# Twelve more bf16 matmuls of constants per expert, into the PSUM bank of the turned x

**Profile.** How to read it: one execution, slowest core, us unless ns; L and a number is a source line. 1 busy time by engine, 2 the same in 40 slices (tenths; PEclk the granted TensorE clock), 3 DMA queues, 4 the chain that set the end, 5 groups by cost and what they waited for, 6 DMA issues and landing times. The chain is left out here.

```text
span 5139.0 us, 86937 instructions
## 1 busy us (share of the span) xinstructions
PE 4527.8 (88%) x25280; PEld 2589.0 (50%) x25280; DVE 2757.1 (54%) x5552; ACT 2429.0 (47%) x3873; POOL 2041.5 (40%) x1276
## 2 busy tenths in 40 slices
PE   7747999999999999487799999999699999999799
PEld 3324555555555555354333333333456566655587
DVE  8757777777777777454444544544333343333100
ACT  2226898888889888222244444444222222222000
POOL 6539999999999999221000000000100000000021
PEclk9878999999999999798677777777799999999655
DMA  4542222222222212376323333332310111100352
GB/s 138 173 154 73 76 68 76 65 72 68 78 74 64 69 41 66 99 221 186 86 77 83 87 82 81 85 84 74 89 38 29 32 38 35 38 25 14 98 134 57
DMA packets 438967, 413.97 MB, mean 81 GB/s; under 512 B 236979, under 2 KB 343629, under 8 KB 435818
## 3 DMA queue, kind: packets, MB, share of 16 engines
q1 hardware_dynamic: 432202, 396.63, 27.2%
q0 software_dynamic: 6688, 16.41, 1.3%
HBM read 276.51 MB, written 136.05 MB: 80 GB/s over the span
## 5 line engine op out<-in xcount | busy, mean ns | idle before, releaser
L335 DVE CUSTOM_DVE_ANT_0 first_negated<-first_ps_scores,first_masks 128x1024 f32<-128x1024 f32 x768 | 934.7, 1222 | 379.0 <-PE first_ps_scores L248 223.3
L387 ACT ACTIVATE first_probs<-first_negated,first_row_min 128x1024 f32<-128x1024 f32 x768 | 905.5, 1179 | 155.2 <-DVE first_row_min L335 155.1
L260 PE MATMUL first_ps_probs_t<-first_ident,first_probs 128*128 128x128 f32 x6144 | 827.2, 278 | 109.8 <-ACT first_probs L387 57.6
L1626 DVE CUSTOM_DVE_ANT_0 pd_negated<-pd_ps_scores,pd_masks 128x128 f32<-128x128 f32 (+7 forms) x768 | 559.1, 756 | 603.1 <-PE pd_ps_scores L1526 597.9
L260 PEld LDWEIGHTS first_ps_probs_t<-first_ident,first_probs 128*128 128x128 f32 x6144 | 695.8, 142 | 363.0 <-issue 198.0
L898 POOL TENSOR_TENSOR lepe_total<-lepe_total,lepe_product 96x1024 f32<-96x1024 f32 x360 | 865.8, 2405 | 2.2
L1646 ACT ACTIVATE pd_weights<-pd_ps_ring 128x512 f32<-128x512 f32 x864 | 469.0, 594 | 623.2 <-PE pd_ps_ring L1551 621.0
L888 POOL TENSOR_TENSOR lepe_product<-lepe_image,lepe_weights 96x1024 f32<-96x1024 f32 x360 | 698.9, 1943 | 25.9
L396 ACT COPY first_probs_t<-first_ps_probs_t 128x512 f32<-128x512 f32 x1152 | 644.6, 598 | 100.4 <-PE first_ps_probs_t L260 100.3
L248 PE MATMUL first_ps_scores<-first_keys,first_queries 96*128 96x512 bf16 x1536 | 465.3, 384 | 65.5 <-DMA first_keys<-split_k 60.6
L1498 POOL CAST pd_shift<-pd_row_min 128x16 fp32r<-128x16 f32 x48 | 9.4, 196 | 1129.5 <-PE pd_ps_ring L1551 620.0
(11 more groups left out here) (188 smaller groups left out, 5514.8 us busy)
## 6 DMA issues: line engine op xcount, KB each, us to landing
first_masks<-mask SPq DMA_DIRECT2D x96, 512.0 KB, 7.7
pf_w_in<-w_gate_up SPq DMA_DIRECT2D x32, 696.0 KB
split_k<-pa_parts SPq DMA_DIRECT2D x96, 192.0 KB
first_queries<-split_q SPq DMA_DIRECT2D x96, 192.0 KB, 2.6
first_keys<-split_k SPq DMA_DIRECT2D x96, 192.0 KB, 2.7
q_parts<-pc_parts SPq DMA_DIRECT2D x16, 768.0 KB
k_parts<-pc_parts SPq DMA_DIRECT2D x16, 768.0 KB
pd_k_one<-k_parts SPq DMA_DIRECT2D x96, 128.0 KB
```

Source lines behind the costliest of these rows:

```text
L260: tr = nc.tensor.transpose(ps_probs_t[:, h % RING, (b - first) * P:(b - first + 1) * P], probs[:, i % 2, b * P:(b + 1) * P], ident[:, :])
L335: nc.vector.tensor_tensor_reduce(negated[:, i % 2, 0:wide], ps_scores[:, i % 2, 0:wide], added, -1.0, 3.0e38, ALU.add, ALU.min, row_min[:, ...
L387: nc.scalar.activation(probs[:, i % 2, 0:wide], negated[:, i % 2, 0:wide], ACT.Exp, bias=row_min[:, i % items:i % items + 1], scale=-1.0). ...
L1626: nc.vector.tensor_tensor_reduce(negated[:, i % 2, 0:wide], ps_scores[:, i % 2, 0:wide], masks[:, SEQ - wide:], -1.0, 3.0e38, ALU.add, ALU ...
```

**Starting point.**

| what | value |
|---|---|
| median of 3 runs | 5153.2 us (5150.55 to 5160.57) |
| the profiled execution: its own time, its span | 5140.9 us, 5139.0 us |
| TensorE busy (matmuls) | 4527.8 us, 88% of the span |
| VectorE, ScalarE, GpSimd busy | 54%, 47%, 40% |
| mean granted TensorE clock | 0.863 |
| the last slices of 40, granted clock in tenths of full speed | ...9999999655 |
| DMA over the span | 80 GB/s |

**Reference program.**

```python
# H = 192, E = 32 experts, I = 464, CAP = 48 rows per expert, all float32
xb = x[token_buf].reshape(E, CAP, H)
gu = jnp.einsum('ech,ehf->ecf', xb, W_gate_up)        # H x 928 per expert
g, u = jnp.split(gu, 2, axis=-1)
inter = jax.nn.silu(g) * u
yb = jnp.einsum('eci,eih->ech', inter, W_down)        # 464 x H per expert
yb = yb * w_buf.reshape(E, CAP, 1)
routed = jnp.zeros((T, H), x.dtype).at[token_buf].add(yb.reshape(E * CAP, H))
```

**Modification.** Before the two transposes of an expert, twelve bf16 matmuls run into the bank that the transposes then overwrite. Both operands are one tile of ones, [128, 512], which GpSimd fills once ahead of its first gather; 96 of its columns are the weights. Nothing reads what these matmuls write. TensorE waits once for the fill.

```diff
@@ experts_phase @@
+    STEADY = 12
...
+        steady = sb("steady", [P, BANK], BF16)
...
+        steady_set = sem("steady_set")
@@ gpsimd @@
+                nc.gpsimd.memset(steady[:, :], 1.0).then_inc(steady_set, 1)
                 for n in range(SLOTS):
                     gather(0, n, True)
@@ tensor @@
                 pe.wait_ge(ident_loaded, 16)
+                pe.wait_ge(steady_set, 1)
 
                 def turn(g, n):
...
                     pe.sem_inc(pe_turn, 1)
+                    for k in range(STEADY):
+                        nc.tensor.matmul(ps_x[:, n % 2, :], steady[:, 0:CHUNK], steady[:, :], start=True, stop=True)
                     for c in range(CHUNKS):
                         tr = nc.tensor.transpose(ps_x[:, n % 2, c * CAPACITY:(c + 1) * CAPACITY], x[slot][:, c * CHUNK:(c + 1) * CHUNK], ident[0:CAPACITY, 0:CAPACITY])
                     tr.then_inc(x_turned.sem, 1)
```

**Forecast.** TensorE at half clock was taken to bound the last 309 us. At 8.4 us on average, 31 experts gain 31 us and some 4 us are lost on the first, cold burst: about 5126 us, range 5092 to 5190.

**After the run.** Faster: a run takes 0.64% less time than it did.

The changed kernel takes 5132.22 us (median of 8 runs, 5115.95 to 5147.06) against 5162.68 us before in the same comparison: a ratio of 0.9936, 95% interval 0.9908 to 0.9963. It is faster by 0.64%, and the time lies inside the predicted range. The profiled span went from 5139.0 to 5120.7 us.

A forecast was written before the change was run, and what follows sets the result against it.

The forecast's parts named there:

- What bounds the phase: Last 309 us: TensorE is the limit, busy in every microsecond between 4850 and 5000 us at clock 0.50, waiting on nothing.
- The weights: Experts' weight loads: 1.07 MB in 7.7 us needs 139 GB/s, which the queue has shown it can bring.
- The price: Twelve added matmuls per expert: 0.22 us each, 2.6 us at full clock and 5.2 us at half clock.
- An expert at full clock: One expert with the added matmuls: 3.5 + 1.4 + 0.2 + 2.6 = 7.7 us, 1.7 less than before.
- How often the clock is lost: Experts' phase: the grant rises once per expert, and the first product will often end it again.
- The average: Mean time per expert in the last stretch: 8.4 us, gaining 31 x 1.0 = 31 us.
- a quarter of the work at half clock: Experts' phase: the share of work expected without the full clock, given with 8.4 us per expert.
- The sum: Whole kernel: 31 us gained over 31 experts, some 4 us lost on the first, cold burst, so about 5126 us.
- The ways it could have gone slower: Experts' phase: the clock granted only briefly, about 5205 us, or never rising, 5319 us; slower was given 0.32.
- a grant of 3.5 us per expert and no more: Sparse first product drops the clock for every expert: 11.1 us each, kernel about 5205 us; slower overall 0.32.
- a clock that never rises: Experts' phase stays at half clock: 5.2 x 32 = 166 us more, 5319 us; thought unlikely, no separate chance.

**Why the prediction was right, and where it was off.**

**The cause.** The added matmuls make the time longer by what they cost and shorter by what TensorE's clock gives. In the experts' phase TensorE was busy all the time before, at a granted clock of 0.50 (1.2 GHz); with twelve dense 512-column matmuls per expert it is granted 0.90, and an expert takes 8.58 us in place of 9.40 (29 of them from 4845.80 to 5094.54 us). The first products fell from 202.6 to 115.0 us in all, the second from 88.7 to 68.8, and the added matmuls took 97.4. The same first product takes 3.45 us where the clock is 1.00 and 6.42 where it is 0.50. Work of any kind on TensorE does not do it: with 26 float32 records of 48 columns per expert in the place of the twelve, the clock stayed at 0.50 but for one rise of some 3 us and the last two second products, and the kernel took 5287.46 us, against 5157.44 before.

**What bounds the phase.** The prediction said that TensorE does, with nothing to wait for. It held: TensorE is busy in every microsecond from 4850 to 5100 us after the change too. The weights were said to be no limit at 7.7 us per expert. That held as well, also where single experts took 6.46 us with six added matmuls.

**The price.** It was set at 0.22 us per matmul at full clock, 2.6 us for twelve, from two bf16 matmuls in the attention. Measured were 2.72 us for twelve (start to start) and 5.31 for twenty-four. The Trainium skill, "TensorE: Matmul & The Clock Gate", section "Wait — 56ns, not 53.3ns?", has 215.7 ns from one such matmul to the next at full clock; the trace is near it, with 221 ns where twenty-four stand in a row.

**An expert at full clock.** Predicted 7.7 us; measured 7.76 (4856.38 to 4864.14 us).

**How often the clock is lost.** The prediction said that the grant would rise once per expert and that the first product would often end it. The first half missed: it rises about once in two experts, because it is kept through one first product and lost at the end of the next (second products of 1.43 and 2.73 us in turn, 15 of 30 at full clock). The average was set at 8.4 us and is 8.58. The words given for it, a quarter of the work at half clock, do not match that figure: a quarter would make 7.7 x 1.25 = 9.6 us. Read as a quarter of the time it would make 8.8 us. In the trace the loss is 8.58 - 7.76 = 0.82 us per expert, a tenth of the work, and by the granted clock of 0.90 a fifth of the time. So the average was chosen rather than derived, and that it came out near is in part luck.

**The sum.** 31 us were to be gained and 4 lost at the start, net 27. The trace shows (9.40 - 8.58) x 31 = 25 us gained; the first product starts 5.6 us later (4830.18 to 4835.73), of which 2 us were there before the phase began, so 3.6 are the cost that was set at 4. Net, the phase is 20.3 us shorter, and the profiled spans differ by 18.3 us. The timed ratio, 0.9936 with its interval, is a gain of 19 to 47 us on 5163. Why the medians, 30 us apart, show more than the two profiles is not settled; the profile before was of one of its faster runs (5140.9 us).

**The ways it could have gone slower.** One was a grant of 3.5 us per expert and no more, 5205 us. It did not come about, because a first product at full clock does not always lose the grant, even whole; the one loss seen before the change (1.00 at 5034 us, 0.50 by 5038) was taken for the rule. Why it is every other one and not every one, no run here shows. In these runs both the place of the dense matmuls and their number decide how often the grant is kept. With the same twelve between the halves of the first product the clock stays at 1.00 (30 of 30 second products at full clock), an expert takes 7.57 us, and the kernel 5099.17 us. With twenty-four ahead of an undivided first product it is kept for 29 of 30, but they cost more than they give (5191.00 us); with six ahead, for 13 of 30. The other way was a clock that never rises, 5319 us; it rose to 0.90.

The Trainium skill, "TensorE: Matmul & The Clock Gate", section "What's actually happening", says that the clock gate goes by how busy the PE has been recently. By the busy share of the profile this alone would not tell the cases apart: TensorE was 100% busy at 0.50 before the change, and at 0.50 again with the sparse matmuls. What differs between those and the changed kernel is the kind of work: the matmuls added there stream 512 bf16 columns for each weight load, the sparse ones and the first product 48 in float32.

**What to carry to other kernels.**

Where TensorE is busy without a pause at a granted clock of 0.50, as here with matmuls of 48 columns, dense dummy matmuls are worth a try: here up to about twenty of 512 columns per 9.4 us of half-clock work could pay, by estimate. Take fewer rather than more, and place them inside the longest sparse stretch. By the experts' phase of the profiles, 345.1 us before, six ahead of the first product gave 299.5, twelve 324.8 and twenty-four 377.3, while twelve in its middle gave 293.8. The timed medians are 5112.05, 5132.22, 5191.00 and 5099.17 us; the intervals of the first and the last overlap, as do those of six and twelve, so the order within these pairs rests on the profiles. Work out the full-clock time of the loop first; half of the loop's time is the most there is to win, and each dummy is paid at 0.22 us out of it.

**What was not expected of the hardware.**

The clock follows a pattern that repeats with the work: in the changed kernel two experts take 17.1 us and the loss falls at the end of every other first product from 4864 us on, where an uneven sequence was expected. Nor is the loss tied to one point of the work: it comes a little earlier from pair to pair, so that the first product at whose end it falls took 3.45 us at 4902.73 us and 3.67 at 5090.86. With six dense matmuls behind the second product, 2.7 + 2.7 us at half clock, a lost grant came back for every expert but one; with the second product alone, 2.73 us, it had come back once in the phase before its last microsecond of matmuls. And with twelve the grant withstood a whole first product of 3.4 us in half of the cases, although the same product had lost it the one time that it was seen before.
